# Two of sixteen low-half subtractions per tile on GpSimd instead of VectorE

## What was changed

The low halves of blocks 1 and 8 of every tile are made on GpSimd, with the same subtraction and a semaphore of their own; VectorE leaves them out and makes fourteen. GpSimd does both between its two roots of a tile (in the last tile, ahead of its one root). TensorE waits for blocks 1 and 8 on the new semaphore, and for the others on the old one, whose count leaves the two out.

```diff
--- before.py
+++ after.py
@@ -111,6 +111,13 @@
 
 A_STEPS = 12
 
+WT_LOW_ASIDE = (1, 8)
+
+
+def low_count(o):
+
+    return sum(i not in WT_LOW_ASIDE for i in range(o + 1))
+
 
 def phase_a(nc, io, scratch, w, at, next_h_last, inputs, stages, rc_stored, piece_in):
 
@@ -195,7 +202,8 @@
         x_in = [sig(f"x_in{b}", 1, unit=16, batches=1) for b in range(B)]
         wt_in = [sig(f"wt_in{s}", O // SLOTS, unit=16) for s in range(SLOTS)]
         wt_hi_ready = sig("wt_hi_ready", O)
-        wt_lo_ready = sig("wt_lo_ready", O)
+        wt_lo_ready = sig("wt_lo_ready", O - len(WT_LOW_ASIDE))
+        wt_lo_aside = sig("wt_lo_aside", len(WT_LOW_ASIDE))
         wt_used = sig("wt_used", O, places=SLOTS)
         joint_ready = sig("joint_ready", M - 1)
         joint_taken = sig("joint_taken", M, places=M)
@@ -331,7 +339,10 @@
             def joint_part(q, b, first, count):
                 for o in range(first, first + count):
                     s = o % SLOTS
-                    wt_lo_ready.item(pe, q, b, o + 1)
+                    if o in WT_LOW_ASIDE:
+                        wt_lo_aside.item(pe, q, b, WT_LOW_ASIDE.index(o) + 1)
+                    else:
+                        wt_lo_ready.item(pe, q, b, low_count(o))
                     for m in range(M):
                         if o == 0:
                             joint_taken.place(pe, q, b, m + 1)
@@ -661,11 +672,21 @@
                 nc.gpsimd.tensor_tensor(rstd[:, which], veps[:, which], half_neg[:], ALU.pow
                                         ).then_inc(rstd_ready[which].sem, 1)
 
+            def wt_low(q, b, i):
+                o = WT_LOW_ASIDE[i]
+                wt_hi_ready.item(pool, q, b, o + 1)
+                nc.gpsimd.tensor_tensor(wt_lo[:, o % SLOTS], wt[:, o % SLOTS], wt_hi[:, o % SLOTS].bitcast(F32),
+                                        ALU.subtract).then_inc(wt_lo_aside.sem, 1)
+
             def period(q, b, nxt):
                 root(q, nxt, 0)
+                wt_low(q, b, 0)
+                wt_low(q, b, 1)
                 root(q, b, 1)
 
             def closing(q, b):
+                wt_low(q, b, 0)
+                wt_low(q, b, 1)
                 root(q, b, 1)
 
             root(0, 0, 0)
@@ -801,6 +822,8 @@
 
             def wt_low(q, b, first, count):
                 for o in range(first, first + count):
+                    if o in WT_LOW_ASIDE:
+                        continue
                     wt_hi_ready.item(dve, q, b, o + 1)
                     nc.vector.tensor_tensor(wt_lo[:, o % SLOTS], wt[:, o % SLOTS], wt_hi[:, o % SLOTS].bitcast(F32),
                                             ALU.subtract).then_inc(wt_lo_ready.sem, 1)
```

## What the kernel has to compute

```python
h = layer_norm(x, ln1_g, ln1_b)
k = time_shift(h, mix_k) @ Wk_t.T
v = time_shift(h, mix_v) @ Wv_t.T
r = sigmoid(time_shift(h, mix_r) @ Wr_t.T)
wkv_out, _ = wkv(-exp(time_decay), time_first, k, v)   # a recurrence over time
x = x + r * wkv_out
h2 = layer_norm(x, ln2_g, ln2_b)
rc = sigmoid(time_shift(h2, cmix_r) @ Wr_c.T)
...
h1 = einsum('gmh,goh->gmo', xg, W1) + b1[:, None, :]   # 8 groups, W1 2048 x 512
h2 = einsum('gmo,gho->gmh', h1, W2) + b2[:, None, :]   # no nonlinearity between the two
```

## Baseline

| | |
|---|---|
| time, median of 3 | 2029.1 us (2028.32 to 2030.41) |
| profiled execution | 2029.25 us, its span 2027.2 us |
| granted TensorE clock, mean | 0.989 |
| busy: TensorE matmul / weight load | 1942.6 us (96%) / 1605.8 us (79%) |
| busy: VectorE | 1513.5 us (75%) |
| busy: ScalarE | 1172.0 us (58%) |
| busy: GpSimd | 184.6 us (9%) |
| low halves of the blocks, VectorE L805 | 128 of 1219 ns, 154.3 us |

### Profiler output for the unedited kernel

One profiled execution on the slowest core, in us unless ns is written; L12 is line 12 of the kernel. 1 busy time (PEld: TensorE's weight loads), 2 busy tenths in 40 slices (PEclk: granted clock), 3 DMA queues, 4 the chain that ended last, 5 costly groups with the idle time before them and its releaser, 6 DMA issues.

```text
span 2027.2 us, 25310 instructions
## 1 busy us (share of the span) xinstructions
PE 1942.6 (96%) x9056; PEld 1605.8 (79%) x9056; DVE 1513.5 (75%) x2326; ACT 1172.0 (58%) x2568; POOL 184.6 (9%) x105
## 2 busy tenths in 40 slices
PE   5999999999999988999999999999997999999988
PEld 4788888888888877888888888888786887788876
DVE  7999999999898986655555655555457777787787
ACT  6777777787878766323222222232246777776772
POOL 0000000000000000010110101011012111110131
PEclk9999999999999999999999999999999999999999
DMA  4243435353534366514225051331630112110121
GB/s 168 61 165 127 169 123 172 99 193 98 197 107 164 125 212 235 186 53 135 95 93 168 20 187 68 120 130 58 226 95 20 49 68 68 68 57 26 54 68 47
DMA packets 116098, 231.99 MB, mean 114 GB/s; under 512 B 12379, under 2 KB 13147, under 8 KB 112901
## 3 DMA queue, kind: packets, MB, share of 16 engines
q1 hardware_dynamic: 101365, 196.80, 29.5%
q10 hardware_dynamic: 14608, 33.58, 4.3%
HBM read 179.68 MB, written 50.66 MB: 114 GB/s over the span
## 4 chain that ended last, share of the span: by engine, by line
PE 53%; ACT 4%; DVE 3%; issue 1%; POOLq 0%; POOL 0%; DVEq 0%; ACTq 0%
PE b_wide L87 8%; PE b_wide L88 8%; PE b_wide L89 8%; PE b_pair L87 6%; PE b_pair L89 6%; PE b_pair L88 6%; ACT c_pr L1804 2%; PE b_spare L87 2%; PE b_spare L89 2%; PE b_spare L88 2%; PE b_bias_sum L88 1%; PE b_bias_sum L89 1%; PE b_bias_sum L87 1%; PE b_wide L1525 1%; DVE c_pt_lo L2237 0%
## 5 line engine op out<-in xcount | busy, mean ns | idle before, releaser
L1932 ACT ACTIVATE b_relu<-b_wide 128x512 f32<-128x512 f32 x128 | 76.6, 599 | 481.2 <-PE b_wide L89 481.2
L2371 DVE TENSOR_TENSOR b_sq<-b_relu 128x512 f32<-128x512 f32 x128 | 89.7, 701 | 212.2 <-ACT b_relu L1932 212.2
L87 PE MATMUL a_joint<-a_wt_hi 128*128 128x512 f32 x512 | 203.6, 398 | 10.7 <-DVE a_wt_lo L805 10.7
L87 PE MATMUL b_wide<-in_hi,w_hi 128*128 128x512 f32 x512 | 201.3, 393 | 3.6 <-POOLq L2094 3.6
L88 PE MATMUL a_joint<-a_wt_lo,a_wt_hi 128*128 128x512 f32 x512 | 201.2, 393 | 0.0
L89 PE MATMUL a_joint<-a_wt_hi,a_wt_lo 128*128 128x512 f32 x512 | 201.1, 393 | 0.0
L88 PE MATMUL b_wide<-in_lo,w_hi 128*128 128x512 f32 x512 | 200.0, 391 | 0.0
L89 PE MATMUL b_wide<-in_hi,w_lo 128*128 128x512 f32 x512 | 199.9, 390 | 0.0
L87 PE MATMUL b_pair<-b_wv_hi,sq_hi 128*128 128x512 f32 x512 | 199.5, 390 | 0.0
L88 PE MATMUL b_pair<-b_wv_lo,sq_hi 128*128 128x512 f32 x512 | 199.4, 389 | 0.0
L89 PE MATMUL b_pair<-b_wv_hi,b_sq_lo 128*128 128x512 f32 x512 | 199.4, 389 | 0.0
(11 more groups left out here) (324 smaller groups left out, 4810.2 us busy)
## 6 DMA issues: line engine op xcount, KB each, us to landing
a_wt<-w_dram SPq DMA_DIRECT2D x128, 512.0 KB, 3.7
w<-w_dram SPq DMA_DIRECT2D x128, 256.0 KB, 2.8
a_x<-x_dram SPq DMA_DIRECT2D x8, 1024.0 KB, 5.3
h_scratch<-a_h ACTq DMA_DIRECT2D x8, 1024.0 KB, 4.5
x_scratch<-a_x ACTq DMA_DIRECT2D x8, 1024.0 KB, 6.2
wc_scratch<-a_k ACTq DMA_DIRECT2D x32, 256.0 KB, 5.0
rc_scratch<-a_going ACTq DMA_DIRECT2D x32, 256.0 KB, 2.0
x<-x_scratch SPq DMA_DIRECT2D x32, 256.0 KB, 5.9
```

The lines of the kernel that those rows point to most:

```text
L87: nc.tensor.matmul(out, s_hi, m_hi, start=start, stop=False)
L1932: nc.scalar.activation(relu[:, o % 2], wide[o % 2][:], ACT.Relu).then_inc(relu_done.sem, 1)
L2371: nc.vector.tensor_tensor(sq[:, o % 2], relu[:, o % 2], relu[:, o % 2], ALU.mult).then_inc(sq_done.sem, 1)
```

## Forecast, written ahead of the run

TensorE was taken to bound the first phase, so only the edges pay: 2029.1 - 1.1 (first tile) - 0.3 (last tile) = 2027.7 us, range 2024.5 to 2031.0, no change by the 0.2% bound (chance 0.86).

## On the chip

Change in run time: +0.35%.

The changed kernel takes 2035.74 us (median of 6 runs, 2033.58 to 2038.28) against 2028.94 us before in the same comparison: a ratio of 1.0035, 95% interval 1.0022 to 1.0047, so 6.8 us slower. The profiled executions span 2035.2 and 2027.2 us.

A forecast was written before the change was run, and what follows sets the result against it.

The forecast's parts named there:

- TensorE bounds the phase, so freeing VectorE pays little: First phase: TensorE's matmuls cover 98.57 of 100 us; VectorE's savings pay only where TensorE waits for it.
- GpSimd is early enough at block 8: Block 8's low half, some 2.52 us on GpSimd, is ready near 290.4, before TensorE comes to it at 293.45.
- Each block moved takes 1.14 us off VectorE and adds nothing to it: In each of eight tiles, two subtractions of about 1.14 us pitch leave VectorE; no slow-down enters the sum.
- The mutual slow-down: GpSimd and VectorE slow each other over sixteen shared stretches, 1 us each reaching TensorE: 2044 us; chance of slower 0.07.
- VectorE's idle slots, and 3 us of room at block 8, stand against a slow-down: VectorE's 0.75 and 0.68 us idle before the mixed-input low half, and block 8's room, speak against the 2044 us case.
- The edges were to give 1.4 us: First tile's 3.05 us wait at 74.53 gives 1.1 us; last tile's 0.34 us wait at 761.04 goes.
- The longest wait there: Last tile: TensorE's 5.6 us wait hangs on ScalarE and a transfer, and stays.

The follow-up runs named there:

- block 8 later: The changed kernel with one more wait: in seven mixed tiles GpSimd starts block 8 after VectorE's first low half of the v input; 2032.07 us, ratio 1.0017.

## Review

### Why the prediction was wrong

The forecast was 2027.7 us (2024.5 to 2031.0), no change; the kernel took 2035.74 us against 2028.94. The main cause: in these traces, while GpSimd's subtraction ran, a VectorE subtraction, scan or other instruction with two SBUF operands, or a tensor_scalar of the norm, did not run, and the other way round. The sixteen subtractions stretched one VectorE instruction each by about 2.1 us. The run that kept them but let TensorE neither wait for their result nor read it took 2035.95 us; the same kernel with them left out took 2026.65 us.

- **TensorE bounds the phase, so freeing VectorE pays little: right.** With both subtractions gone from VectorE and none on GpSimd the kernel gained only 1.9 us (ratio 0.9989, 0.9981 to 0.9997), of 2 x 8 x 1.14 = 18 us freed. TensorE's waits of up to 1.4 us for the mixed input stayed, and the steady stretch (six tiles, 527 us) was the same as before within 0.02 us. The forecast for this part alone was 1.4 us, all at the edges; that the two numbers are close is in part luck. In the trace of that kernel TensorE's wait in the first tile was 2.07 us where it had been 3.05, and the first tile 2.2 us shorter, but the last tile was 2.5 us longer (its long wait 6.52 us for 5.57, and the granted clock 0.64 from 777.3 to 782.0 us, behind a wait of 2.42 us), and the first phase ended where it ended before (last matmul at 795.15 against 795.13 us).
- **GpSimd is early enough at block 8: right.** In the steady tiles its subtraction took 3.19 us there, not 2.52, and still was early. To read the high half instead and not wait for GpSimd was no faster (2035.95 against 2035.74 us, in two comparisons), and the trace shows no wait for GpSimd's low halves.
- **Each block moved takes 1.14 us off VectorE and adds nothing to it: this is the step that failed.** The change was priced with the two engines side by side at their lone durations, 1.22 and 2.52 us. In fact each move took 1.14 us off VectorE and put about 2.1 us on it, a net +1 us. Times sixteen that is 16 us, and the profile shows 15.8 us: VectorE's busy time went from 1513.5 to 1529.3 us with sixteen instructions fewer. The mutual slow-down was named as the strongest way to the slow side, but as 1 us reaching TensorE at every site, 2044 us, with a chance of 0.07. That all sixteen would count was wrong, and so was the weight, as nothing in the forecast's sum stood for the slow-down: near block 8 VectorE runs without idle time in the trace of before (287.60, 288.74, 289.88, 291.01 us are starts of consecutive instructions), so a hold-up there moves what stands behind it.
- **VectorE's idle slots, and 3 us of room at block 8, stand against a slow-down: right for block 1 in the steady tiles, wrong to lean on for block 8.** Block 1's hold-up falls ahead of VectorE's waits for ScalarE (0.53, 0.75 and 0.68 us before the running sum), which swallow it: with block 1 alone on GpSimd the kernel took 2029.20 us, ratio 1.0005 (0.9996 to 1.0013), though VectorE's product was stretched from 1.23 to 3.31 us. The 3 us of room were GpSimd's, not VectorE's: behind block 8 the next VectorE work, the second low half of v and the two of r, feeds TensorE directly. With block 8 alone the kernel took 2034.51 us, 1.0030 (1.0020 to 1.0041). The steady stretch grew by 4.56 us there and by 4.78 us with both. That is 0.9 us a tile, as the tile shown also grew (94.08 to 95.00 us); of the sixth and last site only the first 0.25 us fall into the stretch.
- **Its place makes the cost, not its being on GpSimd.** Started 2.2 us later, counted from TensorE's transposes of the recurrence's result, and beside the gate products that read PSUM, block 8's subtraction stretched nothing in the seven mixed tiles, and the steady stretch came back to 527.54 us against 527.36 before and 532.14 after the change.
- **The edges were to give 1.4 us: wrong.** In the first tile TensorE's 3.05 us wait at 74.53 became 2.50 us at 75.67, and a new one of 1.22 us stands at 65.69, behind a scan that GpSimd's block 1 stretched from about 1.3 to 3.36 us. In all four kernels with block 1 on GpSimd the first tile is 0.9 to 1.0 us longer than before (113.43 to 113.56 against 112.58 us), and with block 8 alone there it is as before (112.55). In the last tile the 0.34 us wait at 761.04 became one of 1.23 us, behind VectorE's subtraction at 757.67, stretched to 3.27 us. The longest wait there, which was to stay at 5.6 us, became 3.09 us behind a new one of 1.06. The forecast counted two waits for weights' low halves, 8.6 us, from a reading that ended at 760 us; over the whole first phase there were four, 10.7 us, and the fourth, 1.72 us at 778.45, became 1.92 us at 784.60.

The Trainium skill, page "SBUF — State Buffer", section "Who interferes with whom", says that a VectorE instruction with two SBUF inputs contends with a GpSimd instruction that reads SBUF. It says the same of VectorE's two-port modes, which tensor_scalar can enter, and that whichever issues first gets the shared ports for the whole instruction while the other blocks. With that the trace agrees at block 8: the low half at 290.74 us ends 1.08 us behind GpSimd's end, GpSimd's block 8 is longer by 0.8 us where VectorE's instruction was running already, and the gate products with a PSUM operand keep 2.48 us for four beside a GpSimd subtraction of 2.42 us. In one point other rows differ from it. In the run with block 8 later, GpSimd's block 1 started at 344.62 us, while one VectorE subtraction ran; VectorE's next instruction, which started 1.07 us later, still went ahead of it. So who issued first didn't decide there.

The medians differ by 6.8 us, the two profiled executions by 7.9. Of the 7.9 us, 0.9 lie in the first tile, 4.8 in the steady stretch, 1.4 in the last tile and 0.6 behind the first phase, in code that the change doesn't touch; 0.2 were there ahead of GpSimd's first subtraction. Behind the first phase the traces of the seven kernels differ by up to 3.3 us among themselves, with the same code, so the 0.6 us there says nothing of the change. In the last tile of the changed kernel the granted clock fell to 0.61 for 4.4 us behind a wait, as told below. The pair that differs in GpSimd's subtractions alone divides its 9.3 us in the same way: 3.2 in the first tile, 4.5 in the steady stretch, 0.4 in the last tile, none behind the first phase, and 1.2 ahead of GpSimd's first subtraction, which the subtractions can't have made. The kernel with block 8 later took 3 us more than before, not the 0.2 us of its steady stretch; in its trace the first tile is 0.9 us longer and the last 3.5 us, where block 1 still stretches a scan to 3.37 us. How much of the last tile's loss comes from that scan is not shown.

### What to carry to other kernels

Before work is moved from VectorE to GpSimd, list the VectorE instructions that will run beside it: if they read two SBUF operands, or are tensor_scalars like those of this norm, the move can cost VectorE nearly the GpSimd duration (2.1 of 2.4 us here) less what it frees, here 2.1 - 1.1 = +1 us for each block. Put GpSimd's work beside VectorE instructions that read an operand from PSUM, as the gate products here, or ahead of an idle time of VectorE, with a semaphore if need be. Room for the moved work itself is not enough: look for room in the VectorE instructions next to it. In a profile look for it in the maximum duration of a group, since the hold-up counts as busy time and no wait shows it.

### What the runs showed of the hardware

- GpSimd can wait for two VectorE instructions and then hold up a third. In the run with block 8 later its block 1, which takes 2.39 us alone, took 4.55 us at 344.62 us, while VectorE's instructions at 344.56 and 345.69 ran at their usual 1.22 us, and the one at 346.95 took 3.31 us. The same stands twice in the changed kernel (4.54 us at 155.82, 4.02 at 441.87) and in six of the eight tiles with block 1 alone on GpSimd (4.53 to 4.96 us). VectorE and GpSimd in the run with block 8 later:

```profile
344.56 1.22 DVE L829 TENSOR_TENSOR a_wt_lo<-a_wt,a_wt_hi 128x1024 fp32r<-128x1024 f32 x1
345.69 1.22 DVE L810 TENSOR_TENSOR a_v<-a_v,a_aa 128x1024 f32<-128x1024 f32 x1
346.95 3.31 DVE L812 TENSOR_TENSOR a_v<-a_v,a_dl 128x1024 f32<-128x1024 f32 x1
...
344.62 4.55 POOL L678 TENSOR_TENSOR a_wt_lo<-a_wt,a_wt_hi 128x1024 fp32r<-128x1024 f32 x1 [3.64 <-ACT a_wt_hi L435]
```

- Scans are held up too: a tensor_tensor_scan of 128x512 took 3.36 us where a pair of them usually takes 2.46.
- A VectorE instruction that is held up shows as busy. With the subtractions left out VectorE was busy 1495.7 us, with them running on GpSimd and unread 1526.2 us, with the same 2310 instructions.
- After a wait of 1.92 us of TensorE at 784.60 in the changed kernel's last tile the granted clock was 0.61 from 784.6 to 789.0 us, with matmuls 0.43 us apart, that is partly at the lower of its two levels (1.2 GHz); before the change a wait of 1.72 us at the same point of the program left it at 1.00 from 778.45 to 784 us. In the first tile it was 0.79 from 72 to 80 us with the wait of 3.05 us, and 1.00 with one of 2.07 us, in the kernel with the subtractions left out. So a wait of 2.07 us left the clock up in one place where one of 1.92 us brought it down in another.

The clock in the last tile, after the change and before it (the granted clock is the third number from the end):

```profile
784.60:789.00 4.40, 4.40 (x12) 3.51 (x13) 4.40 (x4) 3.16 (x4) 0.00 (x0) 0.61 1.03 387
```
```profile
778.45:784.00 5.55, 5.55 (x24) 4.42 (x24) 5.55 (x5) 4.32 (x6) 0.00 (x0) 1.00 1.04 401
```
